# Loading block cut down to x and the input projection, the other weights split in place during the first two stages

**Profiler page.** One profiled execution on the slowest core, in us unless ns is written; L12 is line 12 of the kernel. 1 busy time (PEld: TensorE's weight loads), 2 busy tenths in 40 slices (PEclk: granted clock), 3 DMA queues, 4 the chain that ended last, 5 costly groups with the idle time before them and its releaser, 6 DMA issues. The chain is left out here.

```text
span 1475.8 us, 24651 instructions
## 1 busy us (share of the span) xinstructions
PE 1223.5 (83%) x8122; PEld 1088.3 (74%) x8122; DVE 958.9 (65%) x2994; ACT 677.2 (46%) x1498; POOL 262.4 (18%) x267
## 2 busy tenths in 40 slices
PE   0888996978799697888987969799597159999997
PEld 0567996956699696667986957699596148888886
DVE  5665766676567656766766676577656975555553
ACT  4625644735266175625635745366274403333331
POOL 3100003310000150100003310000150612333332
PEclk9899997989899889899997988999798559999999
DMA  5005510010263001006510010263510001222221
GB/s 206 29 1 128 126 35 14 1 58 1 57 140 90 15 1 30 29 1 140 133 29 1 1 58 1 67 148 73 222 50 32 0 15 30 37 37 39 40 38 22
DMA packets 45258, 80.34 MB, mean 54 GB/s; under 512 B 8432, under 2 KB 18160, under 8 KB 44496
## 3 DMA queue, kind: packets, MB, share of 16 engines
q1 hardware_dynamic: 36976, 69.19, 17.4%
q0 software_dynamic: 6720, 9.18, 3.9%
q10 hardware_dynamic: 1440, 0.39, 0.1%
HBM read 28.01 MB, written 8.78 MB: 25 GB/s over the span
## 5 line engine op out<-in xcount | busy, mean ns | idle before, releaser
L945 ACT ACTIVATE b_pp<-b_pp,b_nm 128x256 f32<-128x256 f32 x256 | 116.0, 501 | 87.0 <-DVE b_nm L983 86.1
L824 PEld LDWEIGHTS bank<-b_va,b_pt 128*128 128x128 f32 x1024 | 127.7, 191 | 4.1
L824 PE MATMUL bank<-b_va,b_pt 128*128 128x65 f32 x1024 | 128.5, 269 | 0.0
L1233 PE MATMUL bank<-c_v,c_pt 128*128 128x68 f32 x768 | 101.5, 269 | 0.1
L1211 PE MATMUL bank<-c_kv,c_qv 128*128 128x128 f32 (+1 forms) x512 | 95.5, 316 | 7.4 <-ACT c_kv L1326 7.4
L1169 POOL TENSOR_SCALAR c_qv<-c_rot,const 128x512 fp32r<-128x512 f32 x56 | 87.2, 1575 | 77.9 <-ACT c_rot L1322 77.9
L1233 PEld LDWEIGHTS bank<-c_v,c_pt 128*128 128x128 f32 x768 | 98.3, 193 | 1.7 <-DVE c_pt L1433 0.7
L983 DVE CUSTOM_DVE_ANT_0 b_pp<-bank,mask 128x256 f32<-128x256 f32 x256 | 96.9, 417 | 0.0
L100 PE MATMUL bank<-e_up_low,e_xh 128*128 x210 | 89.7, 427 | 1.8 <-DVE e_xl L178 1.8
L1696 ACT ACTIVATE e_th<-bank 128x512 f32<-128x512 f32 x35 | 21.0, 601 | 146.4 <-PE bank L102 146.4
L1425 DVE CUSTOM_DVE_ANT_0 c_pp<-bank,const 128x128 f32<-128x128 f32 (+1 forms) x256 | 80.1, 350 | 9.5 <-PE bank L1211 9.5
(11 more groups left out here) (372 smaller groups left out, 3591.2 us busy)
## 6 DMA issues: line engine op xcount, KB each, us to landing
b_kst<-b_kh SPq DMA_DIRECT2D x128, 128.0 KB, 2.3
k_low_twice<-b_kl SPq DMA_DIRECT2D x128, 128.0 KB, 2.4
b_qst<-b_ql SPq DMA_DIRECT2D x64, 128.0 KB, 2.3
raw_up<-in_w SPq DMA_DIRECT2D x4, 768.0 KB, 10.2
raw_down<-in_w SPq DMA_DIRECT2D x4, 768.0 KB, 12.1
XN<-in_x SPq DMA_DIRECT2D x5, 512.0 KB, 3.4
context<-in_ctxT SPq DMA_DIRECT2D x4, 512.0 KB, 5.7
mask<-in_mask SPq DMA_DIRECT2D x4, 512.0 KB, 6.6
```

The lines of the kernel that those rows point to most:

```text
L824: ins = pe.matmul(O2[u % 2][:, at:at + VW], pt[:, n % 2, kt * S + qt * P:kt * S + (qt + 1) * P], va[:, b * QT + kt, 2 * j + hp, :], start= ...
L945: act.activation(pp[:, n % 3, qt, :], pp[:, n % 3, qt, :], ACT.Exp, bias=nm[:, n % 4, qt:qt + 1], scale=-1.0).then_inc(s["probs_exp"], 1)
L1233: ins = pe.matmul(OB[u % 2][:, at:at + AKV * AVW], pt[:, n % 4, i * P:(i + 1) * P], v[:, b * QT + kt].rearrange("p a b -> p (a b)"), start ...
```

**Old kernel.**

- median of 3 runs: 1479.81 us
- lowest and highest run: 1479.68 and 1483.67 us
- span of the profiled execution, first to last instruction: 1475.8 us
- mean granted TensorE clock: 0.909
- PE, DVE, ACT, POOL busy over the span: 83%, 65%, 46%, 18%

**Task.**

```
u   = layernorm(x);  x1 = x + mamba(u)            # zxbcdt = u @ in_proj_w (256 x 1288): z, conv inputs, dt
      # conv over 4 taps, silu, state-space scan with 8 heads, gate by silu(z), rms norm, @ out_proj_w
x2  = x1 + cross(layernorm(x1), ctx, ctx, mask)   # 16 heads of 64: Wq, Wk, Wv (256 x 1024), Wo (1024 x 256)
x3  = x2 + attention(rmsnorm(x2))                 # causal, 16 heads of 16, rope; wq, wk, wv, wo
out = x3 + moe(rmsnorm(x3))                       # gate (256 x 4), top 2 of 4 experts, hidden 768
```

**Change tried.**

`load_weights` keeps x, win, the small tables and the constants. It now loads win in two pieces, first the columns of dt and conv (1552 a partition), then those of the gate (1024), and splits each as it comes. SP issues the other eight weights behind a wait for all nine small tables, in the order wout, wv, wq, wk, wo, aqkv, awo, gate. Each raw weight lands in the memory of its own low part, which is later worked out in place.

In the first group's `stage_mamba` POOL makes `dd`; DVE scales wout behind the gates; wout, wv, wq and wk are split in seven pieces of 1024 columns, the high parts on ACT (two behind the exponentials of each chunk) and the low parts on DVE (two behind each `mid`). In the first group's `stage_cross` wo (two pieces), aqkv, awo and gate are split: high parts on ACT at steps 3, 7, 11, 15 and 19, low parts on POOL. PE waits for `dd` before its first `mid`, for wout's low part before its first output projection, and for wo's two low parts before `project_out(0)`. Groups 1 to 3 are as before.

The diff, cut to its core:

```diff
+LATE = ("wout", "wv", "wq", "wk", "wo", "aqkv", "awo", "gate")
+IN_MAMBA = ("wout", "wv", "wq", "wk")
...
+def pieces(names, shapes):
+
+    return [(n, k) for n in names for k in range(2 if shapes[n] > 1024 else 1)]
+
+
+def piece_of(tile, n, k, size):
+
+    flat = tile[:].rearrange("p a b -> p (a b)")
+    return flat[:, k * 1024:(k + 1) * 1024] if size > 1024 else flat
...
-            for n, src in raws:
-                sp.dma_start(raw[n][:], src).then_inc(loaded[n], 16)
+            sp.dma_start(raw[:, :, CONV], I["win"][:, :, CONV]).then_inc(s["win_conv_in"], 16)
+            sp.dma_start(raw[:, :, GATE], I["win"][:, :, GATE]).then_inc(s["win_gate_in"], 16)
+            sp.wait_ge(s["small_in"], 144)
+            for n in LATE:
+                sp.dma_start(RAWS[n][:], I[n]).then_inc(s[f"{n}_in"], 16)
...
+            act.wait_ge(s["win_conv_in"], 16)
+            act.activation(high[:, :, CONV], raw[:, :, CONV], ACT.Copy).then_inc(s["win_high"], 1)
+            act.wait_ge(s["win_gate_in"], 16)
+            act.activation(high[:, :, GATE], raw[:, :, GATE], ACT.Copy).then_inc(s["win_high"], 1)
...
+            for k in range(KD):
+                act.wait_ge(s["x_turned"], k + 1)
+                part_high(act, K["uh"][:, k, :], ps[k][:]).then_inc(s["x_high"], 1)
...
+            for i, cols in enumerate((CONV, GATE)):
+                dve.wait_ge(s["win_high"], i + 1)
+                dve.tensor_tensor(low[:, :, cols], raw[:, :, cols], high[:, :, cols].bitcast(F32),
+                                  ALU.subtract).then_inc(s["win_low"], 1)
+            for k in range(KD):
+                dve.wait_ge(s["x_high"], k + 1)
+                part_low(dve, K["ul"][:, k, :], ps[k][:], K["uh"][:, k, :]).then_inc(s["x_low"], 1)
...
+            if g == 0:
+                for k in range(XT):
+                    for j in range(P // HD):
+                        h, c = k * (P // HD) + j, slice(j * HD, (j + 1) * HD)
+                        ins = pool.tensor_scalar(K["dd"][:, k, c], K["const"][:, C_ID + j * HD:C_ID + (j + 1) * HD],
+                                                 K["dpar"][:, h:h + 1], None, ALU.mult)
+                ins.then_inc(w["diagonal_set"], 1)
...
+                if g == 0 and t == 0:
+                    pe.wait_ge(w["diagonal_set"], 1)
...
+            if g == 0:
+                pe.wait_ge(w["mamba_low"], 1)
...
+            def split_high(i):
+                n, k = SPLIT[i]
+                act.wait_ge(*((w["wout_scaled"], 1) if n == "wout" else (w[f"{n}_in"], 16)))
+                act.activation(piece_of(W[n][0], n, k, SIZE[n]), piece_of(RAWS[n], n, k, SIZE[n]),
+                               ACT.Copy).then_inc(w["mamba_high"], 1)
...
                 if t + 2 < GT:
                     masks(t + 2)
+                for i in range(2 * t, min(2 * t + 2, len(SPLIT))):
+                    split_high(i)
...
+            def split_low(i):
+                n, k = SPLIT[i]
+                dve.wait_ge(w["mamba_high"], i + 1)
+                dve.tensor_tensor(piece_of(W[n][1], n, k, SIZE[n]), piece_of(RAWS[n], n, k, SIZE[n]),
+                                  piece_of(W[n][0], n, k, SIZE[n]).bitcast(F32), ALU.subtract).then_inc(w["mamba_low"], 1)
...
+                        if g == 0:
+                            dve.wait_ge(w["wout_in"], 16)
+                            dve.tensor_tensor(RAWS["wout"][:], RAWS["wout"][:],
+                                              K["nw"][:].unsqueeze(2).to_broadcast([P, XT, D]),
+                                              ALU.mult).then_inc(w["wout_scaled"], 1)
...
                     mid(i - 1)
+                    for j in range(2 * (i - 1), min(2 * i, len(SPLIT))):
+                        split_low(j)
...
+            for i, (n, k) in enumerate(SPLIT):
+                pool.wait_ge(w["cross_high"], i + 1)
+                pool.tensor_tensor(piece_of(W[n][1], n, k, SIZE[n]), piece_of(RAWS[n], n, k, SIZE[n]),
+                                   piece_of(W[n][0], n, k, SIZE[n]).bitcast(F32), ALU.subtract).then_inc(w["cross_low"], 1)
...
+                pe.wait_ge(w["cross_low"], 2)
...
+                if n % 4 == 3 and n // 4 < len(SPLIT):
+                    i = n // 4
+                    name, k = SPLIT[i]
+                    act.wait_ge(w[f"{name}_in"], 16)
+                    act.activation(piece_of(W[name][0], name, k, SIZE[name]), piece_of(RAWS[name], name, k, SIZE[name]),
+                                   ACT.Copy).then_inc(w["cross_high"], 1)
...
+                RAWS[n] = nc.alloc_sbuf_tensor_at("raw_" + n, shape, F32, offset=nc.sbuf_base)
+                W[n] = (high, sb(n + "_low", shape, FR))
```

More of the change, by code:

```diff
@@ L179, in part_low, with load_weights @@
                                     in1=high.bitcast(F32), op0=ALU.mult, op1=ALU.subtract)
[L184 to L191, removed]
+LATE = ("wout", "wv", "wq", "wk", "wo", "aqkv", "awo", "gate")
[5 more added lines that the diff above has]
+    return flat[:, k * 1024:(k + 1) * 1024] if size > 1024 else flat
+def load_weights(nc, ctx, I, W, RAWS, K, XN, ps, stored):
+    s = semaphores(nc, ctx, "w", "x_in chain identity_rounded const_in win_high win_low small_in wout_scaled "
+                                 "alog_exp constants_ready diagonal_set x_normed x_turned x_high x_low "
+                                 "mamba_high mamba_low cross_high cross_low win_conv_in win_gate_in")
+    for n in LATE:
+        s[f"{n}_in"] = ctx.enter_context(nc.semaphore(f"w_{n}_in"))
+    CONV, GATE = slice(DI, PROJ), slice(0, DI)
     with ExitStack() as own:
@@ L195, in load_weights @@
         xn = own.enter_context(nc.sbuf_tensor("w_xn", [P, GT, D], F32))
-        raw = {n: own.enter_context(nc.sbuf_tensor(f"raw_{n}", list(src.shape), F32)) for n, src in raws}
+        raw = RAWS["win"]
+        high, low = W["win"]
         block = own.enter_context(nc.Block())
@@ L230, in _ @@
             act.activation(K["alog"][:], K["alog"][:], ACT.Exp).then_inc(s["alog_exp"], 1)
[L232 to L238, removed]
-                    ins = pool.tensor_scalar(K["dd"][:, k, c], K["const"][:, C_ID + j * HD:C_ID + (j + 1) * HD],
-                                             K["dpar"][:, h:h + 1], None, ALU.mult)
-            ins.then_inc(s["diagonal_set"], 1)
-            for i, (n, _) in enumerate(raws):
-                if n in by_pool:
-                    pool.wait_ge(s["high_parts"], i + 1)
-                    pool.tensor_tensor(W[n][1][:], raw[n][:], W[n][0][:].bitcast(F32), ALU.subtract).then_inc(s["low_parts"], 1)
+            for k in range(KD):
+                act.wait_ge(s["x_turned"], k + 1)
+                part_high(act, K["uh"][:, k, :], ps[k][:]).then_inc(s["x_high"], 1)
         @block.vector
@@ L287, in gate_logits, with stage_mamba @@
     ins.then_inc(ready, 1)
-def stage_mamba(nc, ctx, g, I, W, K, XN, XG, CX, ps, s, last):
+def stage_mamba(nc, ctx, g, I, W, RAWS, K, XN, XG, CX, ps, s, w, last):
     with ExitStack() as own:
@@ L322, in stage_mamba @@
         HH = NH // 2
+        SIZE = {n: W[n][0].shape[1] * W[n][0].shape[2] for n in LATE}
+        SPLIT = pieces(IN_MAMBA, SIZE) if g == 0 else []
         block = own.enter_context(nc.Block())
@@ L661, in _, with stage_cross @@
             ch.sync()
-def stage_cross(nc, ctx, g, W, K, XG, CX, KL, ps, s, last):
+def stage_cross(nc, ctx, g, W, RAWS, K, XG, CX, KL, ps, s, w, last):
     with ExitStack() as own:
@@ L701, in stage_cross @@
         RB = (*S3, O2[0])
+        SIZE = {n: W[n][0].shape[1] * W[n][0].shape[2] for n in LATE}
+        SPLIT = pieces([n for n in LATE if n not in IN_MAMBA], SIZE) if g == 0 else []
         block = own.enter_context(nc.Block())
```

40 lines of the change are left out of this document (10 added, 30 removed).

**Estimate beforehand.** It took the loading block, ended by POOL, as a fixed lead-in: -21.3 us there, +2.5 in the first mamba stage, 0 in the cross stage, so 1479.8 - 18.8 = 1461.0 us; 8-in-10 range 1455 to 1469.

**Effect.** Run time went down by 1.2%.

| | before | after |
|---|---|---|
| median of 4 runs | 1479.86 us (1479.68 to 1483.67) | 1459.65 us (1458.14 to 1467.33) |
| ratio, 95% interval | | 0.9881 (0.9853 to 0.9908) |
| span of the profiled execution | 1475.8 us | 1456.3 us |
| PE's first projection | 37.63 us | 15.77 us |
| last DVE row of the first mamba stage | 101.28 us | 81.29 us |

What follows compares the result with a forecast made beforehand.

Steps and rivals of the forecast that it cites:

- What ended the loading block: Loading block before the change: POOL is last, its `dd` waiting for `dpar`, then wk's and wo's low parts, to 37.28 us.
- The block's end: Loading block after the change: one DVE chain ends at 15.95, PE starts at 16.3 instead of 37.63, gaining 21.3 us.
- The small tables: Loading block: without weights beside them the nine tables land at about 11 us, SP's issues end at 15, hidden.
- the other estimate, 8.0: Loading block: landing of `dpar` at 8.0 us, from the Trainium skill's fixed 2.0 us for a DMA.
- The second rival: Loading block: small tables stay slow even alone, PE starts at 27.4, time 1472.1 us; chance 0.07.
- The mamba stage: First mamba stage: added splits fall mostly into DVE's waits; the stage ends 2.5 us later.
- the bound from above, 10.0: First mamba stage: cost of 10.0 us if no wait gives anything back.
- The cross stage: First cross stage: ACT's high parts fall into waits, POOL's low parts into idle time; cost 0 us.
- The bound from above, 3.7: First cross stage: cost of 3.7 us if DVE is slowed by half while POOL's low parts run.
- Around the span: Whole run: the median of the runs stands 4.0 us above the profiled span.
- The third rival: Whole run: shorter rest lowers PE's granted clock; gain eaten from a mean of 0.893, 1490 us at 0.885; chance 0.03.
- The give-back of a shorter rest: PE's first matmuls, at half clock: a shorter rest could give back 1.4 us at best.

Runs made afterwards that it cites:

- the run again: The changed kernel run once more, unaltered, on another chip than its first runs: 1459.43 us, median of 4 runs, ratio 0.9870 against the kernel before.
- the doubled low parts: Changed kernel with each of the first mamba stage's seven low parts worked out twice on DVE: 1464.64 us in one run.
- the long filler: Changed kernel with the mamba stage's seven low parts on POOL and idle PE products, 5 before x's transposes and 8 behind: 1455.46 us, ratio 0.9850.
- the short one: Changed kernel with 8 idle PE products in the loading block, 5 before x's transposes and 3 behind: 1465.44 us in one run.

**Why the prediction was right.**

- **What ended the loading block.** POOL did, as forecast: its order alone gave 3.8 us.
- **The block's end.** Forecast 16.3 and 21.3 us gained; measured 15.77 and 21.86. The items came as priced: win's low part 2.90 (3.0), `ul` 1.28 (1.28), the handing over 0.32 (0.35). The rest of the difference is x, normalised 0.2 us earlier, and the scalings, which took 0.31 us behind `ul` and not 0.45.
- **The small tables.** Taken at 11 (the other estimate, 8.0, was further off), landed at 10.0, SP done at 13.85 and hidden. The second rival (slow even alone, 1472.1) did not come true: with the weights held back they landed 4.6 us after issue. Without the wait they come at 20.5 and the time is 1467.45, because of the weights beside them.
- **The mamba stage.** Forecast +2.5, measured +1.87. The last `mid` was to be 1.4 to 1.7 late and is 1.05; the end adds 0.84 instead of 1.25. A low part takes 1.13 us from its neighbour's start to the next, not 1.25. In the stretches ahead of that PE's clock put +0.8 and -0.8, which cancel; that they cancel is luck, but the run again, with the clock's dip where the kernel before has it, has the second `mid` in the same place. What the doubled low parts show is where the bound from above, 10.0, comes from: beyond the room in the waits each costs nearly its full time (7.3 of 7.9).
- **The cross stage.** Forecast 0. The third stage starts 19.82 earlier and the mamba stage ended 19.99 earlier: 0.17. The bound from above, 3.7, took a slowing by half from the rows of c_rot, 0.49 us alone and 0.72 beside POOL. That is no measure of what POOL can do: POOL's instructions beside those are short (0.3 to 0.7 us), and beside one of 3.5 us DVE lost 3.
- **Around the span.** The one term that was mis-sized by more than the rest: I took 4.0 us between the span and the median of the runs. The profiled execution of the changed kernel took 1458.14 us for a span of 1456.3, so 1.84 us lie around it. The other 2 us of mine were the difference between two executions, which I should have named as such. It hid that the sum fell short: -18.8 forecast, -19.5 in the spans, -20.2 in the medians, where the last 0.7 is no more than executions differ. On the chip of the run again the medians are 18.4 us apart. So the gain is known to some 2 us, and that 1461.0 lies 1.35 from the median is in part luck.
- **The third rival**, PE's grant falling: 0.909 before and after in the two profiled executions, so it did not come true at its size (0.893). At a smaller size it is open. Of the changed kernel's eight executions four were granted 0.906 or less (0.902, 0.903 and twice 0.906), of the 34 executions of the kernel before that ran beside the experiments three (0.904 to 0.906). The one at 0.903 is 8 us longer than the one at 0.909. The grant comes and goes within one kernel, and eight executions are too few to say whether the change makes the low ones more frequent.
- **The give-back of a shorter rest.** The prediction took 1.4 us at best. With fillers DVE's first convolution starts 3.79 us behind PE's first projection, in the kernel before 5.35: 1.56 us.

The Trainium skill ("SBUF — State Buffer", Who interferes with whom) says that a VectorE instruction with two SBUF inputs contends with a GpSimd instruction that reads SBUF, not with one that only writes it. The same page (SBUF: two separate sides) says that whichever of the two starts first has the shared ports for the whole instruction. The runs agree on both: beside POOL's `tensor_tensor` the 512-column product took 2.85 us, beside POOL's memsets (the kernel without splits) 0.68; and the four elements that took 3.31 us began 0.18 us after POOL's 3.47 and ended 0.02 us after it. What the prediction drew from it for the cross loop held as well, since DVE's masked rows (L1024) had a mean of 417 ns before and after.

**What to carry to other kernels.**

- Time ahead of the first product is paid in full when the rest is bound by PE (19.99 us at the end of the mamba stage, 19.5 at the experts), though one execution can hide it under its clock. So bring into it only what the first stage reads, hold the large loads back behind the small ones that someone waits for (here the tables came 10 us earlier and PE started 7.5 us earlier), and put the remaining preparation where an engine waits.
- How much goes into such places is read from the waits, not from the idle time: 13 us of DVE's idle time took 8 us of low parts for 1.9, and the next 7.9 for 7.3.
- Before work goes from VectorE to GpSimd, look at what it then runs beside. Two inputs in SBUF on both sides cost both, and a chain of tiny instructions is hit hardest.

**What the runs showed of the hardware that I had not expected.**

- DVE and POOL, each with inputs in SBUF, stop each other: DVE 768 columns 0.95 to 5.24 us, 512 columns 0.68 to 2.85, 4 columns 0.16 to 3.31; POOL 2048 columns 4.49 to 6.11, eight small products for `dd` 3.36 to 7.23.
- PE's rate after a rest: 2.85 or 3.52 us of rest ahead of the projections and they are 0.43 us apart, as at 1.2 GHz; after 0.69 or 0.30 us, with fillers up to there, they are 0.22 to 0.23 apart, as at 2.4 GHz. The windows' clock column does not always tell: for the changed kernel's first projections (15.7 to 20.9 us, 0.43 apart) it shows 1.00, the same as with the long filler (0.22 apart), and 0.57 with the short one. At the start of a kernel the spacing of the products is the better witness.
- Two tables of 4 KB need 4.6 or 17 us to land, by what the other queue has issued ahead of them.
- Two executions of the same kernel, whose first mamba stages end within 0.23 us of each other, differ by 7.8 us at granted clocks of 0.909 and 0.903. In the 24 us from 494 on the granted clock is 0.79 in one and 0.51 in the other.
- DVE and POOL take turns by whole instructions: one that waits for the other ends about its own time after the other's end (2.16 us for 2.28, 4.35 for 4.49, 0.81 for 0.95).
